# Grouping the maximum matmuls between the score matmuls, and storing the split query and key parts in stack order

**Profiler page.** How to read it: one execution, slowest core, us unless ns; L and a number is a source line. 1 busy time by engine, 2 the same in 40 slices (tenths; PEclk the granted TensorE clock), 3 DMA queues, 4 the chain that set the end, 5 groups by cost and what they waited for, 6 DMA issues and landing times.

```text
span 891.8 us, 14067 instructions
## 1 busy us (share of the span) xinstructions
PE 698.7 (78%) x4303; PEld 390.4 (44%) x4304; DVE 575.6 (65%) x1062; ACT 473.7 (53%) x931; POOL 179.9 (20%) x273
## 2 busy tenths in 40 slices
PE   6491888888888888888888899998971499999920
PEld 5350422222222222222222465555661499999920
DVE  5580688888888888888700466775576155555526
ACT  6231267777777777777755675555550122222226
POOL 1021130000000000000010035443137233333323
PEclk9775589999999999999956999999985699999975
DMA  8999000305040410000070000000624122222244
GB/s 275 143 188 227 31 2 2 73 3 72 3 73 3 60 16 3 1 2 2 3 224 14 1 1 1 1 1 1 197 89 151 64 72 71 70 70 70 65 149 154
DMA packets 42006, 58.99 MB, mean 66 GB/s; under 512 B 8711, under 2 KB 30145, under 8 KB 41825
## 3 DMA queue, kind: packets, MB, share of 16 engines
q1 hardware_dynamic: 36640, 48.46, 22.4%
q0 software_dynamic: 3408, 9.34, 2.9%
q10 hardware_dynamic: 1904, 0.53, 0.3%
HBM read 37.03 MB, written 21.14 MB: 65 GB/s over the span
## 4 chain that ended last, share of the span: by engine, by line
PE 66%; ACT 12%; DMA 5%; issue 5%; DVE 5%; SPq 4%; POOL 3%; ACTq 1%; POOLq 0%; DVEq 0%
PE psum L1280 15%; PE psum L1268 14%; ACT xt L647 9%; PE psum L1530 8%; PE psum L1540 8%; PE psum L1237 4%; DMA qk_parts<-stage 4%; PE psum L1467 3%; PE psum L1402 2%; SPq L347 2%; PE psum L1364 2%; PE psum L1478 2%; POOL x_sorted L531 2%; PE psum L1426 1%; PE psum L1253 1%
## 5 line engine op out<-in xcount | busy, mean ns | idle before, releaser
L822 DVE TENSOR_REDUCE stat<-psum 128x2 f32<-128x1024 f32 x256 | 308.4, 1224 | 61.1 <-PE psum L1237 59.8
L647 ACT ACTIVATE xt<-psum 128x512 f32<-128x512 f32 x512 | 278.0, 595 | 111.0 <-PE psum L1268 98.5
L1268 PE MATMUL psum<-stacks 50*128 50x512 f32 x512 | 134.4, 522 | 66.5 <-ACT xt L647 63.7
L1268 PEld LDWEIGHTS psum<-stacks 50*128 50x128 f32 x512 | 49.9, 191 | 223.5 <-ACT xt L647 202.1
L1280 PE MATMUL psum<-xt,big 128*32 128x512 f32 x1024 | 145.0, 640 | 0.2 <-ACT xt L647 0.2
L1237 PE MATMUL psum<-stacks 48*128 48x512 f32 x512 | 110.2, 432 | 10.1 <-DMA stacks<-qk_parts 8.9
L1530 PEld LDWEIGHTS psum<-xt,v_ring 128*128 128x128 f32 x624 | 77.3, 195 | 3.7 <-issue 1.8
L1530 PE MATMUL psum<-xt,v_ring 128*128 128x128 f32 x624 | 77.8, 279 | 1.1 <-ACT xt L731 0.6
L731 ACT COPY xt<-psum 128x256 f32<-128x256 f32 x39 | 14.5, 372 | 117.3 <-PE psum L1518 117.3
L1540 PE MATMUL psum<-big,xt 128*128 x312 | 74.2, 381 | 0.3 <-issue 0.3
L490 POOL TENSOR_TENSOR mparts<-peak,minus_one 128x16 fp32r<-128x16 f32 x16 | 3.5, 221 | 331.0 <-DVE peak L825 331.0
(11 more groups left out here) (184 smaller groups left out, 885.9 us busy)
## 6 DMA issues: line engine op xcount, KB each, us to landing
stacks<-qk_parts SPq DMA_DIRECT2D x96, 128.0 KB, 6.6
qk_parts<-stage SPq DMA_DIRECT2D x16, 512.0 KB, 13.8
big<-in_L_ffn_W SPq DMA_DIRECT2D x16, 512.0 KB, 8.2
xt<-x_sorted SPq DMA_DIRECT2D x39, 129.0 KB, 2.1
big<-y_token SPq DMA_DIRECT2D x6, 512.0 KB, 8.1
x_ext<-in_x SPq DMA_DIRECT2D x4, 512.0 KB, 8.0
out<-x_ext SPq DMA_DIRECT2D x16, 128.0 KB, 1.7
x_sorted<-big SPq DMA_DIRECT2D x8, 129.0 KB, 3.1
```

The source lines that it names most:

```text
L647: nc.scalar.activation(probs[:, kt % 2 * G + h, :], psum[:, st_bank(i), :], ACT.Exp, scale=SCALE).then_inc(exp_done, 1)
L822: nc.vector.reduce_max(out_, psum[:, 2 * (k % 2):2 * (k % 2) + 2, :], AX).then_inc(sm_free, 1)
L1268: mm = pe.matmul(psum[:, st_bank(i + s), :], stacks[rows_, n % SLOTS, 1, p, kt * P:(kt + 1) * P], stacks[rows_, n % SLOTS, 0, p, q * HALF: ...
```

**Starting point.**

| | us |
|---|---|
| median of 3 runs | 890.01 (882.59 to 896.38) |
| the profiled execution, its own time | 893.59 |
| span of that execution in the trace | 891.8 |
| TensorE busy | 698.7 (78%) |
| VectorE busy | 575.6 (65%) |
| ScalarE busy | 473.7 (53%) |

**Computes.**

```python
def self_attention(x, Wq, bq, Wk, bk, Wv, bv, Wp, bp):
    q = split_heads(binlinear(x, Wq, bq))      # binlinear: x @ (mean|W| * sign(W)).T + b
    k = split_heads(binlinear(x, Wk, bk))
    v = split_heads(binlinear(x, Wv, bv))
    att = jnp.einsum('bhtd,bhsd->bhts', q, k) * 16 ** -0.5
    att = softmax(att, axis=-1)
    y = jnp.einsum('bhts,bhsd->bhtd', att, v)
    return binlinear(merge_heads(y), Wp, bp)

x = layernorm(x + self_attention(x, ...))
x = layernorm(x + cross_attention(x, ctx, ctx, mask, ...))
x = layernorm(x + experts(x, ...))
```

**Modification.** In each key tile of the loop TensorE's order goes from score, maximum, score, maximum, values to score, maximum, maximum, score, values. `qk_parts` now holds the three rows of a stack for each channel in stack order, so the coarse part is written twice; a stack pair is then loaded with 4 DMAs of 48 partitions instead of 12 of 16 partitions. The stores of pieces 0 to 3 are made for channels 0 to 63 first, followed by the load of block 0, and then for the other channels, followed by block 1. The stores of pieces 4 to 11 stand ahead of the loads of blocks 2 and 3. The pieces are numbered so that key and query of one half follow each other. The four cross-attention weights are loaded at unit 2 instead of at the start, and are transposed in unit 14 instead of ahead of the loop; VectorE, not ScalarE, copies them.

```diff
-        qk_parts = dram("qk_parts", (2, 2, B, C, T), F32)
+        qk_parts = dram("qk_parts", (2, B, C, 3, T), F32)
...
-        STACK_LOADS = 2 * 2 * 3 * 16
+        STACK_LOADS = 2 * 2 * 16
...
-            for m, w in enumerate(cross_w):
-                sp.dma_start(w_raw[:, 4 + m], w.rearrange("(a p) c -> p a c", p=P)).then_inc(ld_cross_w, 16)
...
-            def store_parts(j):
-                b, o, m, ch = j // 8, j // 4 % 2, j // 2 % 2, j % 2
-                if j < 8:
+            def store_part(j, part, c0, c1):
+                b, o, ch, m = j // 8, j // 4 % 2, j // 2 % 2, j % 2
+                if part == 0:
+                    sp.wait_ge(hi_done, j + 1)
+                elif j < 8:
                     sp.wait_ge(lo_done, j + 1)
                 else:
                     sp.wait_ge(late_lo, j - 7)
-                sp.dma_start(qk_parts[m, :, b, o * P:(o + 1) * P, ch * HALF:(ch + 1) * HALF].rearrange("j o t -> o j t"),
-                             stage[:, j % STAGED].bitcast(F32)).then_inc(part_stored[j % STAGED], 16)
+                to, n = (m, 2) if part == 0 else (2 - 2 * m, 1)
+                sp.dma_start(qk_parts[m, b, o * P + c0:o * P + c1, to:to + n, ch * HALF:(ch + 1) * HALF],
+                             stage[c0:c1, j % STAGED, part].bitcast(F32).unsqueeze(1).broadcast_to([c1 - c0, n, HALF])
+                             ).then_inc(part_stored[j % STAGED], 16)
...
-                for m, parts in ((0, (0, 0, 1)), (1, (1, 0, 0))):
-                    for j, part in enumerate(parts):
-                        for s in range(2):
-                            row = 64 * s + DH * j
-                            sp.dma_start(stacks[row:row + DH, n % SLOTS, m].bitcast(F32), by_block[m, part, n, s]
-                                         ).then_inc(stack_loaded[n % SLOTS], 16)
+                for m in range(2):
+                    for s in range(2):
+                        sp.dma_start(stacks[64 * s:64 * s + STACK, n % SLOTS, m].bitcast(F32), by_block[m, n, s]
+                                     ).then_inc(stack_loaded[n % SLOTS], 16)
...
-            for j in range(4):
-                store_parts(j)
-            parts_there(0)
-            load_stacks(0)
-            load_stacks(1)
+            for c0 in (0, 64):
+                for j in range(4):
+                    store_part(j, 0, c0, c0 + 64)
+                    if j >= 1:
+                        store_part(j - 1, 1, c0, c0 + 64)
+                store_part(3, 1, c0, c0 + 64)
+                if c0 == 0:
+                    for j in range(4):
+                        sp.wait_ge(part_stored[j], 32)
+                else:
+                    parts_there(0)
+                load_stacks(c0 // 64)
             for j in range(4, 8):
-                store_parts(j)
-            parts_there(4)
-            load_stacks(2)
+                store_part(j, 0, 0, P)
+                store_part(j, 1, 0, P)
+            for j in range(8, 16):
+                store_part(j, 0, 0, P)
+                store_part(j, 1, 0, P)
+                if j == 11:
+                    parts_there(4)
+                    load_stacks(2)
             load_stacks(3)
...
-            for j in range(8, 16):
-                store_parts(j)
             parts_there(8)
             parts_there(12)
             move_rows(0)
             for u in range(UNITS - 1):
                 n = u // 2
+                if u == 2:
+                    for m, w in enumerate(cross_w):
+                        sp.dma_start(cross_raw[:, m], w.rearrange("(a p) c -> p a c", p=P)).then_inc(ld_cross_w, 16)
...
+            project_qk(8)
+            project_qk(9)
...
             for i in range(TILES):
                 max_tile(0, i)
-                if i % 2 == 1:
-                    project_qk(8 + i // 2)
+                if i in (1, 4, 6, 9, 12, 14):
+                    project_qk(10 + (1, 4, 6, 9, 12, 14).index(i))
             for i in range(TILES):
                 if i == AHEAD:
                     shift_tile(0)
                 max_tile(1, i)
-                if i % 2 == 1 and i < 8:
-                    project_v(4 + i // 2)
-                if i == 8:
+                if i % 3 == 1 and i < 12:
+                    project_v(4 + i // 3)
+                if i == 12:
                     pe.wait_ge(s_bin, 1)
                     weight_turn(11, wp_bin)
-                if i == 9:
-                    pe.wait_ge(ld_cross_w, 16 * 4)
-                if 9 <= i < 13:
-                    weight_turn(3 + i, w_raw[:, i - 5])
-                if i == 13:
+                if i == 14:
                     fold_bias()
...
+            def cross_turn(m):
+                pe.wait_ge(ld_cross_w, 16 * 4)
+                if m < 2:
+                    pe.wait_ge(sm_free, max_slot(UNITS - 1, TILES - 1) + 1)
+                else:
+                    pe.wait_ge(cross_kept, m - 1)
+                for a in range(CT):
+                    for o in range(CT):
+                        mm = pe.transpose(psum[:, m % 2, (a * CT + o) * P:(a * CT + o + 1) * P],
+                                          cross_raw[:, m, o, a * P:(a + 1) * P], ident[:])
+                mm.then_inc(cross_turned, 1)
...
+                    if u == UNITS - 2 and 3 <= kt < 7:
+                        cross_turn(kt - 3)
                     scores(u, kt, 0)
                     if maxima:
                         max_tile(u + 2, 2 * kt)
+                        max_tile(u + 2, 2 * kt + 1)
                     scores(u, kt, 1)
-                    if maxima:
-                        max_tile(u + 2, 2 * kt + 1)
                     if kt >= 1:
                         values(u, kt - 1)
```

More of the change, by code:

```diff
@@ L96, in decoder_layer @@
         o_sb = sb("o_sb", [P, HALF])
+        wp_plain = o_sb[:].rearrange("p (a o) -> p a o", a=CT)
         alpha = sb("alpha", [P, 8])
@@ L142, in decoder_layer @@
         FILLED = pos[0]
+        cross_raw = big_f[:, pos[0]:pos[0] + 4 * CT * C].rearrange("p (m a c) -> p m a c", m=4, a=CT)
         sc = carve(4 * HB * S2).rearrange("p (s h k) -> p s h k", s=4, h=HB)
@@ L215, in decoder_layer @@
         late_kept, late_lo = sem("late_kept"), sem("late_lo")
+        cross_turned, cross_kept = sem("cross_turned"), sem("cross_kept")
         st_ready, exp_done, pv_done, o_copied = sem("st_ready"), sem("exp_done"), sem("pv_done"), sem("o_copied")
@@ L293, in decoder_layer, with stored_of @@
         LAST_OT_BANK = ST_BANK
+        def stored_of(j):
+            return 16 * sum(4 if i < 4 else 2 for i in range(j % STAGED, j + 1, STAGED))
         def key_loads(n):
@@ L330, in store_parts @@
                     sp.wait_ge(late_lo, j - 7)
-                sp.dma_start(qk_parts[m, :, b, o * P:(o + 1) * P, ch * HALF:(ch + 1) * HALF].rearrange("j o t -> o j t"),
-                             stage[:, j % STAGED].bitcast(F32)).then_inc(part_stored[j % STAGED], 16)
+                to, n = (m, 2) if part == 0 else (2 - 2 * m, 1)
+                sp.dma_start(qk_parts[m, b, o * P + c0:o * P + c1, to:to + n, ch * HALF:(ch + 1) * HALF],
+                             stage[c0:c1, j % STAGED, part].bitcast(F32).unsqueeze(1).broadcast_to([c1 - c0, n, HALF])
+                             ).then_inc(part_stored[j % STAGED], 16)
             def parts_there(j0):
                 for j in range(j0, j0 + 4):
-                    sp.wait_ge(part_stored[j % STAGED], 16 * (j // STAGED + 1))
-            by_block = qk_parts.rearrange("m j b (g p s d) t -> m j (b g) s d p t", g=NG, p=2, s=2)
+                    sp.wait_ge(part_stored[j % STAGED], stored_of(j))
+            by_block = qk_parts.rearrange("m b (g p s d) j t -> m (b g) s (d j) p t", g=NG, p=2, s=2)
             def load_stacks(n):
-                for m, parts in ((0, (0, 0, 1)), (1, (1, 0, 0))):
-                    for j, part in enumerate(parts):
-                        for s in range(2):
-                            row = 64 * s + DH * j
-                            sp.dma_start(stacks[row:row + DH, n % SLOTS, m].bitcast(F32), by_block[m, part, n, s]
-                                         ).then_inc(stack_loaded[n % SLOTS], 16)
+                for m in range(2):
+                    for s in range(2):
+                        sp.dma_start(stacks[64 * s:64 * s + STACK, n % SLOTS, m].bitcast(F32), by_block[m, n, s]
+                                     ).then_inc(stack_loaded[n % SLOTS], 16)
             def move_rows(v):
@@ L580, in first_part @@
             def first_part(j):
-                o, m = j // 4 % 2, j // 2 % 2
+                o, m = j // 4 % 2, j % 2
                 act.wait_ge(qk_ready, j + 1)
@@ L586, in first_part @@
                 if j >= STAGED:
-                    act.wait_ge(part_stored[j % STAGED], 16 * (j // STAGED))
+                    act.wait_ge(part_stored[j % STAGED], stored_of(j - STAGED))
                 here, scale, bias = psum[:, 4 + j % 4, :], alpha[:, 2 * m + o:2 * m + o + 1], bias_col[:, m, o:o + 1]
@@ L627, in _ @@
```

(16 more changed lines are left out.)

**After the run.** Change in run time: -4.8%.

In paired runs the changed kernel took 847.01 us (median of 4, 842.32 to 849.97) and the kernel before 892.73 us (median of 4). The ratio is 0.9519, with a 95% interval of 0.941 to 0.9628: faster by 4.8%. The profiled execution of the changed kernel took 842.32 us, with a span of 840.5 us.

A forecast was written before the change was run, and what follows sets the result against it. The prediction took TensorE to set the loop's pace, with VectorE next, and DMA to set the pace ahead of it. It summed 890 - 30 - 19 + 4 = 845 us, range 828 to 869.

The forecast's parts named there:

- The size of the loop's gain: Attention loop: second maximum pair moved into TensorE's wait saves 0.27 us for each of 112 tiles with maxima, 30 us.
- the 2.52 worked out: Attention loop: a key tile falls from 2.85 to about 2.52 us, as the 0.33 us maximum pair moves into the wait.
- the 2.58 allowed: Attention loop: tile time after taking only 0.27 us off 2.85, allowing for some of VectorE's load.
- VectorE, named as the next limit: Attention loop: two reductions take 2.41 us a tile, and each unit adds about 1.1 us of other VectorE work.
- The start of the loop: Ahead of the loop, where DMA sets the pace: the loop was expected to start about 19 us earlier.
- faster loads: Ahead of the loop: 48-partition loads at 200 to 300 GB/s move four blocks in 21 to 31 us, not about 46.
- late stores that no longer queue behind the loads of blocks 2 and 3: Ahead of the loop: their wait put 13.00 us into the chain; without it V and unit 1's maxima overlap the DMA.
- The transposes in unit 14: Unit 14: four cross transposes, 1.04 us each, come back on TensorE's path, about 4 us.
- the two terms that were too large: Loop gain of 30 us and loop start about 19 us earlier.
- The three terms of the forecast: Loop 30 us less, start of the loop 19 us earlier, unit 14 transposes 4 us more.
- The way to slower: Whole kernel: old load pace, stores adding 12 us, transposes 4, no gain from grouped maxima; about 906 us, chance 0.02 (over 2%).
- added stores: Ahead of the loop: the third copy adds 4.2 MB of stores, about 12 us.

**Why the prediction was right, and where it was off.**

**The main cause** is the order in the loop: 26.9 of the 51.3 us between the two traces. The prediction said that the second maximum pair would fit into TensorE's wait for the first exponential. It does: with that order alone the kernel before took 857.86 instead of 880.97 us (ratio 0.9755, 0.9667 to 0.9842), and the stretch from the first score to the last maximum fell from 333.5 to 307.0 us. In the changed kernel it is 306.6 us. With everything changed but this order, the wait of 0.45 us was back.

**The size of the loop's gain** was put at 30 us, with 0.27 us for a tile, and was 26.9. The step that was off is the length of a tile: 2.62 us instead of the 2.52 worked out, or the 2.58 allowed. The wait for the exponential ends where it was expected, 1.19 us behind the first scores, but the values then follow the second scores by 0.43 us, where they followed the maxima by 0.33. 112 tiles of 2.85 - 2.62 us give 26. VectorE, named as the next limit, has 2.36 us of reductions in a tile and idles 0.27, so it doesn't bind within a tile.

**The start of the loop** was forecast 19 us earlier and came 13.5 earlier (94.7 against 108.2 us). These are two single executions: further traces had 104.5 and 107.4 us with the old code there and 97.4 with the new. The forecast named two things, without a share for each: faster loads, and late stores that no longer queue behind the loads of blocks 2 and 3. Nothing is left of the gain without the second. With the late stores put back behind those loads, the loop started at 107.7 us. The first did little. The forecast read the old loads as 134 to 146 GB/s, where the trace has 131 to 146. The loads of blocks 0 and 1 in 16 partitions ran at 133 to 142 GB/s in the kernel before and in the changed one with its loads split, and at 127 to 142 in the kernel before with only the new loop order; those of 48 partitions, alone in the queue, ran at 168 to 188, less than the 200 to 300 that I estimated. For blocks 2 and 3 it was 131 to 168 against 170 to 177. With the loads split into 16 partitions again the loop started only 2.4 us later, at 97.1, which is within what executions of one code differ by. The Trainium skill says in SBUF — State Buffer, section Door 1: The DMA port swizzle, that the rate of a transfer depends on how many of SBUF's ports its partitions reach. The two load shapes agree with that in direction, 133 to 142 against 168 to 188 GB/s for blocks 0 and 1, though the size of a load changed along with its partitions.

**What the prediction overlooked** there is the half-by-half start: the first four pieces are stored for 64 channels, waited for and loaded as block 0, before the other 64 channels follow. I had counted only bytes and rates. The stores of 64 channels moved 144 and 209 GB/s where whole ones moved 383 and 381, the two waits for them left the DMA queue idle for most of 2.75 us each, and the halves kept stage slots (the buffers from which the pieces are stored) of the first pieces until 37.6 us. With these stores made whole the loop started at 87.0 us and the kernel took 834.62 us in its one execution, 7.7 us less than the profiled execution of the changed kernel. Of these, 1.2 us were gained ahead of the first store, in the same code, and are chance. The other 6.5 are more than the 5.5 us by which the forecast of the start was too good. In these two traces the start hangs on the end of the queue: with whole stores TensorE had 10.3 us to wait for the shift rows, though its maxima were done. The 16 KB store of those rows took 10.01 us in the changed kernel, behind the load of block 3, and 1.4 us in the kernel before. The Trainium skill states in DMA: Bandwidth & Descriptors, section Queues, rings and completion order, that each DMA engine takes the descriptors of a queue in ring order; the 10.01 us agree. Its section Rules for kernel authors advises one transfer over two to disjoint partition halves, since both use the same engines; the whole stores agree with the advice, though here the wait between the halves had a share in it as well.

**The transposes in unit 14** were to cost 4 us at 1.04 us each, a price read at the half clock (0.50 where it was read). At full clock a group takes 0.66 us, and a tile with one takes 3.21 instead of 2.62 us, so the four cost 2.4 us. The step was right and the price too high. One such tile of the changed kernel (start, us, engine, line, what; from its first scores to those of the next tile):

```profile
413.26 0.50 PE L1287 MATMUL psum<-stacks 50*128 50x512 f32 x2
415.88 0.66 PE L1328 MATMUL psum<-ident,big 128*128 128x128 f32 x4
416.47 0.50 PE L1287 MATMUL psum<-stacks 50*128 50x512 f32 x2
```

**Units 14 and 15** took 61.9 us before and 50.5 after, and the prediction had only the 4 us of transposes there. In the first trace of the kernel before, the granted clock was 0.70 over that stretch (half speed, 1.2 GHz, for most of it); a second trace of the same kernel showed 0.84 and 54.7 us, and the kernel before with only the new loop order, whose code in these units is unchanged, had 0.97 and 49.6 us. So at least 7 of the 11.4 us are chance of that execution. This hid the two terms that were too large: 26.9 + 13.5 + 11.4 - 0.5 is the 51.3 us between the spans. Without those 7 us it is about 44, and with 49.6 us for these units on the side of before it is 39.0. The three terms of the forecast as they came out, 26.9 + 13.5 - 2.4, give 38.0 where it had 45. Against the second trace of the kernel before (span 883.9) the changed kernel's 840.5 is 43.4 us less. That the median of 847 met 845 so closely is in part luck: terms that were some 7 us too large met a kernel before that had lost about as much or more to its clock. The Trainium skill describes in TensorE: Matmul & The Clock Gate, section What's actually happening, a gate that passes half or all of the clock pulses, by how busy TensorE has been. The 0.50 and 1.00 of the stretches agree with the two levels. That it had less to do while slow doesn't show in its busy time in these units, though at half clock the same work takes longer: TensorE was busy for 7.92 to 8.61 us of each 10 us at 0.50 in the kernel before, and for 38.98 of 50.50 us at 1.00 in the changed one. Why the fall lasted longer in one execution than in another of the same code stays open.

**The way to slower** had three parts: loads at the old pace, added stores, and a VectorE so full that the order gives nothing. The added stores came, but the loop still started earlier. With the loads split as before the start was 2.4 us later, no more than executions differ by, and the order gave its gain.

**What to carry to other kernels.**

When an engine waits in the middle of a tile for another engine's first result, work that depends on neither can be moved into the wait: the gain is the part of that work that stood on the path, here 0.33 us less 0.10 us of a later hand-over, times the number of tiles. When a DMA queue paces a start-up, look for what in the queue is needed last and for the gaps in it: with the late stores put back behind loads that nobody awaited the loop started 13 us later, while taking back a load shape that was up to 1.3 times as fast made it 2.4 us later. A stretch whose granted clock differs between two traces of the same kernel has to be left out of the sum before a change is credited with it.

**What the hardware showed.**

The granted clock stayed at half in long stretches in which TensorE was busy about four fifths of the time (24.59 of the 30 us from 450 to 480 us in the first trace of the kernel before, at 0.50), and not in the same places in two executions of the same kernel. Over units 14 and 15 the kernel before had a mean of 0.70 once (61.9 us, 50.47 of them busy) and 0.84 once (54.7 us, 43.30 busy). The changed kernel had 1.00 there (50.5 us, 38.98 busy). The kernel with all but the loop order had, in the longest of its four executions, 0.61 over the first 47.6 us of its loop, with 43.14 us busy, and its loop took 344.2 us where the kernel before took 333.4. The kernel before took 874.49 to 896.38 us over 14 executions. The rows of its first trace at half clock:

```profile
450.00:460.00 10.00, 8.06 (x30) 2.02 (x34) 0.00 (x0) 5.79 (x11) 0.40 (x1) 0.50 0.73 176
460.00:470.00 10.00, 8.61 (x34) 1.83 (x26) 0.00 (x0) 4.97 (x10) 3.46 (x2) 0.50 0.94 353
470.00:480.00 10.00, 7.92 (x32) 2.02 (x34) 0.00 (x0) 6.11 (x12) 0.00 (x0) 0.50 0.01 2
```
